# GNN layer on one core: projection phases merged, and six routed parts instead of five

## The diff under test

The two `project` phases and `degrees` become one phase. It runs 50 pairs of tiles beside the 104 counting steps, two steps per iteration, fully unrolled (52 iterations with counting). Projection lies five iterations behind the counting, so that a pair's counts are complete when two matmuls turn them into columns of the same PSUM bank as the product; ScalarE makes `dinv` from them (Ln, then Exp with scale -0.5) and writes the product out of PSUM with that scale. The row of counts is cleared on GpSimd as the phase goes. The parts behind the gate become six: 24, 22, 20, 14, 12 and 8 tiles, with 248 expert slots for 240, and the last scatter, after the last gather, covers 8 tiles for 16. `strays` keeps its copy of the indices in `work`.

```diff
-ROUTED_AT = [31, 53, 73, 91, 107]
-SCATTERED_AT = [34, 56, 76, 94]
-EXPERTS_AT = [42, 64, 83, 101, 116]
+ROUTED_AT = [31, 53, 73, 87, 99, 107]
+SCATTERED_AT = [34, 56, 76, 90, 102]
+EXPERTS_AT = [42, 64, 83, 99, 111, 122]
-PART_TILES = [24, 22, 20, 18, 16]
+PART_TILES = [24, 22, 20, 14, 12, 8]
...
+    def project(self):
+        RX, RT, BEHIND, SUMS = 4, 3, 3, 2
+        assert 2 * (BEHIND + SUMS) > LAG + 3
...
+                def store_g1(m):
+                    sp.wait_ge(s["g1"], 2 * m + 2)
+                    for a, b in ((0, ROWS16), (ROWS16, P)):
+                        sp.dma_start(table[a:b, 2 * m:2 * m + 2, :], g1[a:b, 2 * m:2 * m + 2, :]).then_inc(g_st, 16)
+
+                iterations((0, NP, load), (RX + 1, NP, store_turned), (RX + 3, NP, store_g1))
...
+                def hots(step):
+                    if step > 1:
...
+                def stats(m):
+                    dve.wait_ge(x_in[m % RX], m // RX * 32 + 32)
+                    for b in range(2):
+                        nc.vector.bn_stats(st[m % 2][:, b, 0:6], xb[m % RX][:, b, :]).then_inc(s["stats"], 1)
+
+                def aggregated(m):
+                    dve.wait_ge(s["stats"], 2 * m + 2)
+                    if m > 1:
+                        dve.wait_ge(s["shift"], m - 1)
+                    nc.vector.memset(scratch, 0.0)
+                    for b in range(2):
+                        bn = nc.vector.bn_aggr(mv[m % 2][:, b, :], st[m % 2][:, b, 0:6])
+                    bn.then_inc(s["var"], 1)
+
+                def count(i, h):
+                    if i < HALF:
+                        hots(2 * i + h)
+                    if i > 0:
+                        add(2 * i + h - 2)
+
+                dve.sem_inc(s["added"], 1)
+                iterations((BEHIND, NP, stats), (0, HALF + 1, lambda i: count(i, 0)), (BEHIND, NP, aggregated),
+                           (0, HALF + 1, lambda i: count(i, 1)))
...
+                def clear(m):
+
+                    if (m + 1) % (CLEAR // 2) == 0:
+                        pool.wait_ge(s["h"], m + 1)
+                        last = 2 * m + 2 == self.NT
+                        w = slice((2 * m + 2 - CLEAR) * P, self.N + G if last else (2 * m + 2) * P)
+                        nc.gpsimd.memset(self.aggT[:, w], 0.0).then_inc(s["cleared"], 1)
+
+                iterations((0, NP, shift_of), (4, NP, clear))
...
+                def counts(step):
+                    pe.wait_ge(s["hot"], step + 1)
+                    if step > 3:
+                        pe.wait_ge(s["added"], 2 * (step - 4) + 3)
+                    for w in range(2):
+                        out = cbank[step // 2 % 2][step % 2][0:1, w * SPAN:(w + 1) * SPAN]
+                        for e in range(WIN):
+                            at = w * WIN + e
+                            mm = nc.tensor.matmul(out, self.one, self.counters[step % 2][:, at // 2, :, at % 2],
+                                                  start=(e == 0), stop=(e == WIN - 1))
+                        mm.then_inc(s["counted"], 1)
+
+                def turned(m):
+                    pe.wait_ge(s["xn"], m + 1)
+                    if m > 1:
+                        pe.wait_ge(s["xnT"], m - 1)
+                    for b in range(2):
+                        for k in range(2):
+                            mm = nc.tensor.transpose(turn[m % 2][:, (2 * b + k) * P:(2 * b + k + 1) * P],
+                                                     xn[m % RX][:, b, k * 128:(k + 1) * 128], self.ident[0:P, 0:P])
+                def project(m):
+                    pe.wait_ge(s["xnT"], m + 1)
+                    pe.wait_ge(s["added"], 2 * min(2 * m + 2 + LAG, NS) + 1)
+                    if m > 1:
+                        pe.wait_ge(s["g1"], 2 * m - 2)
+                    for b in range(2):
+                        at = (2 * m + b) * P
+                        nc.tensor.matmul(hbank[m % 2][0:P, 2 * F + b:2 * F + b + 1], self.aggT[0:1, at:at + P],
+                                         self.ones[0:1, 0:1], start=True, stop=True)
+                    for b in range(2):
+                        for k in range(2):
+                            mm = nc.tensor.matmul(hbank[m % 2][0:P, b * F:(b + 1) * F], xnT[m % RT][:, b, k, :],
+                                                  self.gW1[:, k, :], start=(k == 0), stop=(k == 1))
+                iterations((0, HALF, lambda i: counts(2 * i)), (BEHIND + 1, NP, turned),
+                           (0, HALF, lambda i: counts(2 * i + 1)), (BEHIND + SUMS, NP, project))
...
+                def log_of_degrees(m):
+                    act.wait_ge(s["h"], m + 1)
+                    nc.scalar.activation(self.dinv[:, 2 * m:2 * m + 2], hbank[m % 2][0:P, 2 * F:2 * F + 2], ACT.Ln,
+                                         bias=self.ones[0:P, 0:1]).then_inc(s["lnd"], 1)
+
+                def inverse_roots(m):
+                    act.wait_ge(s["lnd"], m + 1)
+                    at = self.dinv[:, 2 * m:2 * m + 2]
+                    nc.scalar.activation(at, at, ACT.Exp, scale=-0.5).then_inc(s["dinv"], 1)
+
+                def norm(m):
+                    act.wait_ge(s["shift"], m + 1)
+                    act.wait_ge(s["rstd"], m + 1)
+                    act.wait_ge(x_in[m % RX], m // RX * 32 + 32)
+                    if m >= RX:
+                        act.wait_ge(s["xn_turned"], m - RX + 1)
+                    for b in range(2):
+                        ins = nc.scalar.activation(xn[m % RX][:, b, :], xb[m % RX][:, b, :], ACT.Identity,
+                                                   scale=self.x_rstd[:, 2 * m + b:2 * m + b + 1],
+                                                   bias=self.x_shift[:, 2 * m + b:2 * m + b + 1])
+                    ins.then_inc(s["xn"], 1)
+
+                def keep_turned(m):
+                    act.wait_ge(s["xn_turned"], m + 1)
+                    if m >= RT:
+                        act.wait_ge(xT_st[m % RT], m // RT * 16)
+                        act.wait_ge(s["h"], m - RT + 1)
+                    nc.scalar.activation(xnT[m % RT].rearrange("p b k n -> p (b k n)"), turn[m % 2][:, 0:4 * P],
+                def keep_g1(m):
+                    act.wait_ge(s["dinv"], m + 1)
+                    for b in range(2):
+                        nc.scalar.activation(self.nodes1[0:P, (2 * m + b) * F:(2 * m + b + 1) * F],
+                                             hbank[m % 2][0:P, b * F:(b + 1) * F], ACT.Copy,
+                                             scale=self.dinv[:, 2 * m + b:2 * m + b + 1]).then_inc(s["g1"], 1)
+
+                kept = BEHIND + SUMS + 1
+                iterations((kept, NP, log_of_degrees), (BEHIND, NP, inverse), (kept, NP, inverse_roots),
+                           (BEHIND + 1, NP, norm), (kept, NP, keep_g1), (BEHIND + 2, NP, keep_turned))
...
-        hot_flat, dst = (self.onehot[b][:, :, :].rearrange("p a b -> p (a b)") for b in range(2))
+        hot_flat, dst = self.onehot[0][:, :, :].rearrange("p a b -> p (a b)"), self.work
...
-        k.project(0)
         k.strays("strays0", None)
-        k.degrees()
-        k.end_phase()
-        k.project(1)
+        k.project()
```

More of the change, by code:

```diff
@@ L140, in inverse_std @@
         self.nc.scalar.activation(out, out, ACT.Exp, scale=-0.5).then_inc(done, 1)
[L142 to L162, removed]
     def allocate(self):
@@ L260, in setup @@
         whole, tmp, found = take(ET), take(ET), take(1)
-        self.xnT = [take(2 * P).rearrange("p (k n) -> p k n", k=2) for _ in range(2)]
         self.pairs = take(SPAN).bitcast(BF16).rearrange("p (m e) -> p m e", e=2)
@@ L415, in _ @@
                 dve.wait_ge(taken, n + 2)
[L418 to L431, removed]
-        take = self.carve(self.work)
[L433 to L440, removed]
+    def project(self):
+        nc, t, EPT, F, C, NS = self.nc, self.t, self.EPT, self.F, self.C, self.NS
+        NP = self.NT // 2
+        HALF = NS // 2
+        s = {k: self.sem("p1_" + k) for k in (
+            "stats", "var", "ln", "rstd", "scaled", "shift", "xn", "xn_turned", "xnT", "h", "lnd", "dinv", "g1", "hot", "counted",
+            "added", "cleared")}
+        RX, RT, BEHIND, SUMS = 4, 3, 3, 2
+        assert 2 * (BEHIND + SUMS) > LAG + 3
+        x_in = [self.sem(f"p1_x_in{b}") for b in range(RX)]
+        xT_st = [self.sem(f"p1_xnT_stored{b}") for b in range(RT)]
+        g_st = self.sem("p1_g1_stored")
+        take = self.carve(self.work)
+        xb = [take(2 * C)[0:P].rearrange("p (b c) -> p b c", c=C) for _ in range(RX)]
+        xn = [take(2 * C)[0:P].rearrange("p (b c) -> p b c", c=C) for _ in range(RX)]
+        st = [take(16)[0:P].rearrange("p (b s) -> p b s", b=2) for _ in range(2)]
+        mv = [take(4)[0:P].rearrange("p (b s) -> p b s", b=2) for _ in range(2)]
+        scaled, scratch = take(2)[0:P], take(1)[0:1]
+        take = self.carve(self.rows_flat[:, 0:2 * self.ET])
+        xnT = [take(4 * P).rearrange("p (b k n) -> p b k n", b=2, k=2) for _ in range(RT)]
```

(191 more changed lines are left out.)

## What the kernel has to compute

```python
xn  = layernorm(x)
deg = 1 + count of edges at each dst;  dinv = rsqrt(deg)
h1  = xn @ gnn_W1                                   # 256 -> 128
hid = relu(dinv[d] * segment_sum(dinv[s] * h1[s]) + b1)   # first aggregation over edges + loops
gnn = (dinv[d] * segment_sum(dinv[s] * hid[s])) @ gnn_W2 + b2   # second aggregation
mix = linear_attention_block(xn)                    # qkv, layernorms, two-layer GELU MLP
x   = x + gnn + mix
gate = layernorm(x) @ Wg + bg                       # 8 experts, top 2 of each node
out = x + sum over the node's two experts of (gelu(layernorm(x) @ W1[e] + b1[e]) @ W2[e] + b2[e])
```

## Where the time went without the edit

| what | us |
|---|---|
| time, median of 3 | 5245.34 |
| the profiled execution's own time | 5236.66 |
| its span | 5234.9 |
| first DMA of `project(0)` issued | 43.38 |
| `degrees`: L657, 200 matmul instructions for 100 tiles, busy (granted clock 0.50) | 42.1 |
| first DMA of `project(1)` issued | 264.92 |
| first and last start of the gather, L708 | 388.6 and 4825.4 |
| L516, one bn_aggr of VectorE | 0.178 |
| L639, one copy of a projected tile by ScalarE | 0.266 |
| L2003, 200 gathers of the combines, GpSimd busy | 253.6 |

### One profiled run, no edit

How to read it: one execution, slowest core, us unless ns; L and a number is a source line. 1 busy time by engine, 2 the same in 40 slices (tenths; PEclk the granted TensorE clock), 3 DMA queues, 4 the chain that set the end, 5 groups by cost and what they waited for, 6 DMA issues and landing times.

```text
span 5234.9 us, 67269 instructions
## 1 busy us (share of the span) xinstructions
PE 3710.1 (71%) x20512; PEld 3203.6 (61%) x20512; DVE 1861.4 (36%) x5406; ACT 1458.9 (28%) x3646; POOL 3746.0 (72%) x4146
## 2 busy tenths in 40 slices
PE   5767887666666676666577764488768868877894
PEld 4646776555555555555456543378658767766784
DVE  7542222444444444443344422122212312311443
ACT  2251111222222222222222200044324423423331
POOL 2137777777777777777777777777777777777677
PEclk8858888666666666666676655589869878977997
DMA  3153333333333333332333323366646655655886
GB/s 91 46 152 101 106 104 93 84 90 85 91 87 88 87 89 87 88 87 75 111 87 94 85 73 90 95 184 189 187 114 193 192 152 172 197 164 159 222 217 181
DMA packets 490701, 639.86 MB, mean 122 GB/s; under 512 B 130760, under 2 KB 400431, under 8 KB 489999
## 3 DMA queue, kind: packets, MB, share of 16 engines
q1 hardware_dynamic: 332684, 365.92, 23.5%
q0 software_dynamic: 157696, 269.98, 20.2%
HBM read 470.37 MB, written 164.69 MB: 121 GB/s over the span
## 4 chain that ended last, share of the span: by engine, by line
POOL 34%; issue 11%; PE 4%; DMA 2%; DVE 0%; ACT 0%; SPq 0%; DVEq 0%; POOLq 0%; ACTq 0%
POOL gathered_rows L708 28%; POOL expert_in_rows L1719 4%; POOL onehot L2003 2%; PE bank L1852 2%; PE bank L1837 2%; DMA onehot<-expert_out_rows,slots 0%; DMA gathered_rows<-g_table,idx 0%; DMA work<-xm_rows 0%; DMA expert_in_rows<-work,slots 0%; SPq L86 0%; PE bank L727 0%; ACT aggT L1890 0%; DMA expert_out_rows<-aggT 0%; PE bank L1870 0%; ACT L1890 0%
## 5 line engine op out<-in xcount | busy, mean ns | idle before, releaser
L708 POOL DMA_INDIRECT gathered_rows<-g_table,idx x3328 | 3157.3, 949 | 1024.0 <-issue 1012.4
L727 PE MATMUL bank<-onehot,gathered_rows 128*128 128x80 f32 x6656 | 1586.1, 348 | 1199.9 <-DMA gathered_rows<-g_table,idx 1186.7
L727 PEld LDWEIGHTS bank<-onehot,gathered_rows 128*128 128x128 f32 x6656 | 1278.6, 246 | 1561.5 <-DMA gathered_rows<-g_table,idx 1008.7
L771 DVE TENSOR_TENSOR aggT<-aggT,bank 128x80 f32 x416 | 99.1, 238 | 1232.4 <-PE bank L727 1223.5
L1837 PE MATMUL bank<-nodes,aggT 128*125 x1920 | 481.9, 396 | 12.1 <-ACT aggT L1890 6.9
L1837 PEld LDWEIGHTS bank<-nodes,aggT 128*125 128x125 f32 x1920 | 357.8, 197 | 62.0 <-issue 15.9
L1890 ACT ACTIVATE aggT<-bank,work 128x125 f32<-128x125 f32 x960 | 271.0, 368 | 357.3 <-PE bank L1852 296.0
L2003 POOL DMA_INDIRECT onehot<-expert_out_rows,slots x200 | 253.6, 1268 | 82.9 <-issue 56.0
L748 DVE TENSOR_TENSOR onehot<-bank,dstT 128x1280 f32<-128x1280 f32 x208 | 308.5, 1483 | 0.1
L1852 PE MATMUL bank<-work,nodes 128*128 128x125 f32 x1920 | 278.4, 306 | 30.7 <-ACT aggT L1890 30.7
L1852 PE MATMUL bank<-work,aggT 128*128 128x125 f32 x1920 | 279.7, 307 | 28.4 <-ACT aggT L1890 27.9
(11 more groups left out here) (190 smaller groups left out, 4797.7 us busy)
## 6 DMA issues: line engine op xcount, KB each, us to landing
gathered_rows<-g_table,idx POOLq DMA_INDIRECT x3328, 2.5
aggT<-in_ffn_W SPq DMA_DIRECT2D x97, 512.0 KB
nodes<-in_ffn_W SPq DMA_DIRECT2D x88, 512.0 KB
expert_in_rows<-zeros SPq DMA_DIRECT2D x120, 250.0 KB
work<-expert_in_rows SPq DMA_DIRECT2D x120, 224.0 KB
expert_out_rows<-aggT SPq DMA_DIRECT2D x120, 224.0 KB
xnT_tiles<-gathered_rows SPq DMA_DIRECT2D x100, 125.0 KB, 2.1
more<-xnT_tiles SPq DMA_DIRECT2D x100, 125.0 KB
```

The lines of the kernel that those rows point to most:

```text
L708: nc.gpsimd.indirect_dma_start(self.rows[:, k, :], None, table, bass.IndirectOffsetOnAxis(ap=idx[par][:, e:e + 1], axis=0)).then_inc(got[k ...
L727: mm = nc.tensor.matmul(window[w][:, 0:SPAN], self.rows[:, k, :], onehot[par][:, e, :], start=(e % WIN == 0), stop=(e % WIN == WIN - 1))
```

## Timing with the edit

New time over old: 0.9867, so faster.

The changed kernel takes 5178.5 us (median of four runs, 5161.15 to 5183.51) against 5245.9 before: ratio 0.9867, 95% interval [0.9843, 0.9890], a gain of 67 us where 119 were forecast. The profiled execution has a span of 5181.8 us. The two profiled executions lie on opposite sides of their medians (5236.66 us before, against 5245.9; 5183.5 us after, against 5178.5), so their spans differ by 53.1 us where the medians differ by 67.

The account below looks back on a forecast made before the run. GpSimd's gathers were taken to set the pace from the first gather, VectorE and TensorE nearly evenly the merged phase before it. 5245.3 - 115 (earlier first gather) - 4 (last stretch) = 5126 us, between 5106 and 5156 in 8 of 10 cases.

Parts of the forecast that it names:

- the merged phase at 4.1 us for each iteration, one pair of tiles: Merged projection and counting, before the first gather: 4.1 us per pair, TensorE and VectorE nearly even; 205 us for 50 pairs.
- TensorE's 4.0 to 4.4 us: TensorE per merged pair: counts 1.50, transposes 0.86, products 1.20, two columns of degrees 0.4 to 0.85 us.
- VectorE's 3.8: VectorE per merged iteration: 3.23 us from the first projection, plus one bn_stats (0.41) and one aggregation (0.18), about 3.8 us.
- the forecast first gather (274): End of the stretch before the gathers: first gather at about 274 us instead of 388.6, 115 us earlier.
- a whole phase at 0.50: Strongest opposing case: TensorE granted 0.50 in the merged phase, about 6.5 us a pair, phase 120 us longer, kernel about 5250.
- the bound of the kernel: From the first gather GpSimd's gathers set the pace, so whatever the stretch before it loses, the kernel loses.
- 4 us of gain: Last stretch: GpSimd waits little, 23.6 us for VectorE's sums; fewer combines left after TensorE's lengthened work; 4 us gained.

## Looking back

### Why the prediction was right in its direction and wrong in its size

Forecast were 5126 us, between 5106 and 5156; the measured median is 5178.5, against 5245.9 before.

**The step that failed: the merged phase at 4.1 us for each iteration, one pair of tiles.** It was the larger of two sums of work, TensorE's 4.0 to 4.4 us and VectorE's 3.8, and it took for granted that TensorE would find its inputs ready. The waits between engines were not followed, and ScalarE did not appear in the sum at all. In the changed kernel a pair takes 4.76 us at full clock and 5.31 in the mean. That is 1.2 us a pair more than forecast (0.66 by the waits at full clock, 0.55 by the clock's falls), 59 us over 49 pairs, of the 61 us between the forecast first gather (274) and the measured one (334.8).

**The main cause of the measured outcome is a ring through ScalarE's order of work:** waits that run from TensorE to ScalarE and back, once for each pair, with neither engine full. ScalarE had the logarithm of a pair's degrees, which waits for TensorE's latest product, ahead of the normalisation of a later pair, which needed nothing of that product; TensorE could not transpose, nor go on to the next product, before that normalisation. With ScalarE's stages put in another order, and not one instruction added or taken, the kernel takes 5078.5 us against 5178.5, the first gather starts at 241.1 us, and TensorE works without a gap at 3.52 us a pair. With the normalisation alone moved it takes 5098.0. The Trainium skill, TensorE: Matmul & The Clock Gate, section Architectural detail: the array is 16× 32×32, not 1× 128×128, states that ScalarE's queue is strictly first in, first out; the trace agrees, with the logarithm starting at 152.22 us, the three small activations behind it from 152.38 on, and the normalisation only at 152.91, 0.10 us after the start of the last of them, and TensorE waiting for it until 154.03.

**The clock nearly doubled the miss.** The granted clock was named as a danger, as a whole phase at 0.50; what came was a part of it: the mean was 0.81 between 60 and 310 us, and a pair at half clock took 7.02 us (6.5 had been forecast). Sixteen useless matmuls per pair in TensorE's idle time, with the ring left in, held the clock at 1.00 and took some 29 us off: 5149.5 us. The profiled spans of the two orders of ScalarE's work differ by 104.6 us. By the first gather, 29.1 of them are the clock (334.8 to 305.7), 52.0 the ring through the normalisation (to 253.7) and 12.6 the rest (to 241.1). The last 10.9 lie behind the first gather; 9.8 of them are the gathers' own busy time (3164.7 and 3154.9 us), which nothing here ties to ScalarE's order. The same page of the Trainium skill, section What's actually happening, says that the slow clock is the default and activity releases it; the filler's 29 us agree with that in direction. But the first projection of the kernel before idled more (TensorE busy 97 of 140 us between 60 and 200) and kept 1.00, so idle time alone did not decide it here; what did stays open.

**Right:** the bound of the kernel. 53.8 us less ahead of the first gather gave 53.1 us less of span, since what stands behind it took as long as before (4846.3 and 4847.0 us). Also right in kind was TensorE's sum: once the ring is gone the phase runs at TensorE's own pace, and that pace, 3.52 us, is below the forecast because the listed durations of neighbouring groups overlap (0.75 + 0.65 + 0.75 + 0.59 + 1.14 = 3.88 from the rows). Adding durations from a timeline gave 10% too much.

**VectorE's 3.8 us was not its work.** It was the distance from one tile to the next in the first projection before, 3.23 us, with two operations added, and VectorE was called the bound there although it was busy only 48 of 60 us. The waits in that distance went into the sum. Without the ring VectorE is busy 53.4 of 60 us, 3.1 us a pair, and a pair takes 3.52.

**The six parts:** 4 us of gain were forecast. Gathers and last stretch together took 4846.3 us before and 4847.0 after; with the merged phase and five parts 4853.5, and the kernel took 5175.8 against 5178.5 us. GpSimd does the same 200 scatters and 200 combines wherever they stand. The last stretch is 12.5 us shorter than before, and the gathers 13.2 us longer: 6 by four scatters that moved ahead of the last gather (28 behind it for 32), the rest by the gathers' own durations (3164.7 us busy against 3157.3), which differ as much between kernels with six parts. In the last stretch the combines' wait for VectorE's sums did shrink, from 23.6 to 3.3 us, but a wait for stored expert rows grew from 3.4 to 17.3. Gathers and last stretch took 4836.1 to 4847.0 us in the four kernels with six parts, and 4846.3 and 4853.5 in the two with five. A gain of a few us is possible and not shown.

### What to carry to other kernels

When phases are merged, do not stop at each engine's sum of work: write down every engine's order within one iteration and follow each wait, and look for a ring that goes through the order of an engine that the sum left out. An operation that waits for the newest result of another engine belongs behind all that is ready, and an engine with half its time free can still set the pace. When both engines of a pair report waits for each other and neither is full, the order is the first thing to change; here that added no instruction.

### What the runs showed of the hardware

- Filling short regular gaps can hold the clock: with TensorE idle 1.16 us of every 4.76, the granted clock fell to 0.50 for three stretches of some 24 us in one phase; with 0.80 us of filler in the gap it stayed at 1.00 until the phase ran out. More work made the kernel some 29 us faster. Such gaps do not always cost it: the first projection before kept 1.00 with more idle time.
- The kernels with the gap scatter more: 5161 to 5184 us with six parts and 5169 to 5185 with five, over four runs each, against 5149.4 to 5153.4 with the filler and 5076.9 to 5083.4 without the ring. The falls stood at other places in the two profiled executions (near 107, 168 and 278 us; near 70, 200 and 265), with the first gather at 334.8 and 329.5. That the falls make the spread is likely and was not traced run by run.
- Matmuls of one column are not free: four of them (two columns of degrees in float32) are listed with 0.59 us at full clock and 0.99 at half, half of what the product of two tiles takes (1.14 and 2.07). The changed kernel at half clock:

```profile
178.05 0.99 PE L556 MATMUL bank<-ones,aggT 1*125 1x1 f32 x4
178.97 2.07 PE L560 MATMUL bank<-gnn_W,gathered_rows 128*125 128x128 f32 x8
```
